# VectorE makes both halves of Q and K, and ScalarE copies the accumulated quarter one exponential sooner

## The chip, the cores and the metric

The kernel runs on one core of a Trainium2 chip. The metric is the device time of one execution in microseconds (us), as the median of several. The core's engines are TensorE (PE in the rows, PEld for its weight loads), VectorE (DVE), ScalarE (ACT), GpSimd (POOL) and SyncE (SP), which here issues the DMAs. Each works through its own list of instructions in order, and they wait for one another by semaphores.

## The reference

The input x has 8 images of 256 channels and 32x32 positions. Two attention layers with 8 heads of 32 channels come first, then a layer with one head, then a whitening of x and a colouring with the covariance of a style image. The change lies in the two layers with 8 heads. The second of them, cut to what matters (the first is the same but for names and scale):

```python
xn = ((xg - mu) * jax.lax.rsqrt(var + EPS)).reshape(b, c, t)        # 32 groups of channels
xn = xn * gn_scale[None, :, None] + gn_bias[None, :, None]
qkv = jnp.einsum('oc,bct->bot', w_qkv, xn) + b_qkv[None, :, None]
q, k, v = jnp.split(qkv.reshape(b * NUM_HEADS, 3 * (c // NUM_HEADS), t), 3, axis=1)
wts = jnp.einsum('bct,bcs->bts', q * scale, k * scale)
wts = jax.nn.softmax(wts.astype(jnp.float32), axis=-1).astype(qkv.dtype)
a = jnp.einsum('bts,bcs->bct', wts, v).reshape(b, c, t)
hh = jnp.einsum('oc,bct->bot', w_proj, a) + b_proj[None, :, None]
return (x_flat + hh).reshape(b, c, h, w)
```

## The kernel before

**Units, halves and steps.** A unit is one image of one of the two layers, so there are 16 units. Units 0 to 14 are the turns of a loop on every engine, unit 15 is written out behind it. A unit has two halves (s = 0 and 1, four heads each), and a half has 16 steps: four quarters of 256 queries by four pairs of key blocks. All engines walk the same steps, each with its own list.

**A step on TensorE.** First a burst (L701): four matmuls that write scores of the next half into `quad_ps`, from which only maxima are wanted. Then the first two of the step's four score tiles (L711), then the attend of two steps before (L723 with the values, L728 with ones for the sums), which adds into `avs_ps`, then the other two score tiles. At some steps an item follows: V in steps 2 and 3, the output projection O in steps 5 to 8 of the first half, the group statistics G in step 6 of the second half, Q in steps 9 and 10, K in steps 11 and 12, and the turned maxima T in step 13. Score tiles and items go through `ring_ps`, a ring of three banks. A tile or item may be written when the one three places before it has been read.

**A step on ScalarE.** It takes the four score tiles through an exponential (L511) into `probs`. In steps 1, 5, 9 and 13 it also copies the finished quarter, `avs_ps`, to `avs_sb` (`take_avs`, L529), which needs the attend that TensorE did in this step; the attend of the next step waits for that copy, as it begins a new quarter in the same bank. In the Q and K steps it makes the high half of Q or K (`high`, L517): the f32 item in the bank, plus a bias, rounded to f16.

**A step on VectorE.** It takes the maxima of the burst (`reduce_burst`, L856, 2048 elements a partition), and only then may TensorE write the next burst. Where ScalarE copied a quarter, it inverts the sums (`invert`: L882, L884, L886). In the Q and K steps it makes the low half (`low`, L875): the bank plus the bias, less the high half; this is what frees the bank. In steps 2 and 3 of the second half it gathers statistics of a later image (L213), and in step 3 it also copies that image's scales into `gn_norm` (`take_norm`, L908 to L910). Step 13 begins with the row maxima (L861) of the half whose last Q and K were just made, and step 13's burst of these follows.

**GpSimd** adds the two key blocks of each step's `probs` (L437, the pair sum, needed by the attend two steps later), divides the quarter by its sums (L443) and makes the low half of the result (L449).

What sets the order is the code alone: each engine's instructions are written out in the order of the steps, and a wait holds all that stands behind it on its engine.

Of the kernel before, what the change touches and what calls it, by code (L numbers as in the profile page):

```python
# [17 lines left out]
ALU = mybir.AluOpType  # L18
# [8 lines left out]
HALF = 512  # L27
# [225 lines left out]
def multi_head_layers(nc, t, x_in, w_in, vec_in):  # L253

    X, vec, eps, gmat, ident = t["X"], t["vec"], t["eps"], t["gmat"], t["ident"]
    with ExitStack() as ctx:
# [248 lines left out]
        def _(act):  # L505
# [19 lines left out]
            def take_avs(steps, z, parity):  # L525

                act.wait_ge(step_done, steps)
                act.wait_ge(att_low, z)
                nc.scalar.copy(avs_sb[parity][:], avs_ps[:]).then_inc(avs_taken, 1)  # L529
# [41 lines left out]
            def unit(u):  # L571
                last = is_last(u)
                for s in range(NG):
                    for step in range(STEPS):
                        quarter = step // KEY_PAIRS - 1
                        exponentials(u, s, step, 0)
                        if step % 4 == 3:
                            if s == 0 and quarter == 0:

                                act.wait_ge(ring_full, ring_index(u, 0, 6, HG) + 1)  # L580
                            if s == 0 and quarter == 2:

                                act.wait_ge(ring_full, ring_index(u, 0, 8, HG) + 1)
                            high_part(quarter_count(u, s, quarter), quarter % 2, s if quarter >= 0 else 1 - s,
                                      quarter % QUARTERS)
                        exponentials(u, s, step, 1)
                        exponentials(u, s, step, 2)
                        if step % 4 == 1:
                            take_avs(step_count(u, s, step - LAG), quarter_count(u, s, quarter), quarter % 2)
                        if s == 0 and step in NORM_AT and not last:  # L590
                            norm_ready(u + 1, *NORM_AT[step])
                            if step == min(NORM_AT):
                                act.wait_ge(ring_full, ring_index(u, 0, 3, HG) + 1)
                        exponentials(u, s, step, 3)
                        if s == 0 and step in NORM_AT and not last:
                            norm((u + 1) % B, u + 1, *NORM_AT[step])
                        item = item_at(s, step, last)
                        if not item:
                            continue
                        kind, i = item  # L600
                        bank, count = bank_of(s, step, HG, last), ring_index(u, s, step, HG) + 1
                        if kind == "V":
                            take_v(bank, count, 1 - s, i)
                        elif kind in "QK":
                            if kind == "Q" and i == 0:

                                act.wait_ge(stacked, u * (16 * STACK_DMAS * NG) + 16 * STACK_DMAS * (s + 2))
                                act.wait_ge(bias_taken, u + 1)
                            out = q_high[s] if kind == "Q" else k_high[s]
                            high(bank, count, out, qk_bias[:, "QK".index(kind), s:s + 1], i)  # L610
            with act.Fori(0, MHA_UNITS - 1) as u:
                unit(u)
            unit(MHA_UNITS - 1)
# [227 lines left out]
        def _(dve):  # L841
# [21 lines left out]
            def maxima_as_rows(bank, count, before):  # L863

                dve.wait_ge(ring_full, count)
                if not isinstance(before, int) or before > 0:
                    dve.wait_ge(max_stacked, before * 16)
                nc.vector.tensor_scalar(neg_max[:], bank[0:HG * JB, 0:P], -1.0 / MAX_UNIT, None,
                                        ALU.mult).then_inc(dve_free, 1)

            def low(bank, highs, high_of, low_of, bias, half):

                dve.wait_ge(high_made, highs)
                at = slice(half * HALF, (half + 1) * HALF)
                nc.vector.scalar_tensor_tensor(out=low_of[:, at], in0=bank, scalar=bias, in1=high_of[:, at],  # L875
                                               op0=ALU.add, op1=ALU.subtract).then_inc(dve_free, 1)
# [86 lines left out]
            def unit(u):  # L963
                last = is_last(u)
                after = (u + 1) % MHA_UNITS // B
                for s in range(NG):
                    for step in range(STEPS):
                        if step == BURST_STEP and not (last and s == NG - 1):
                            group_maxima(burst_count(u, s, step) - 1)
                        what = burst_of(s, step, last)  # L970
                        if what:
                            reduce_burst(burst_count(u, s, step), what[1], u * NG + (s + 2) if step == BURST_STEP else None)
                        if step % 4 == 1:
                            quarter = step // KEY_PAIRS - 1
                            invert(quarter_count(u, s, quarter), quarter % 2)
                        if s == 0 and step == BIAS_STEP and not last:
                            if not isinstance(u, int) or u > 0:
                                dve.wait_ge(high_made, high_count(u, 0, -1))
                            nc.vector.tensor_copy(qk_bias[:], vec[:, after, BQ:BK + 1, :]).then_inc(bias_taken, 1)
                        if s == 1 and step in STATS_STEPS and not last:  # L980
                            for i in range(2):
                                chunk = 2 * STATS_STEPS.index(step) + i
                                done = mha_channel_stats(nc, dve, gn, X, (u + 2) % B, chunk)
                            if step == STATS_STEPS[-1]:
                                done.then_inc(gn["stats"], 1)
                                dve.wait_ge(gn["link"], u * CHAIN_LINKS + 2 * CHAIN_LINKS)
                                take_norm((u + 2) // B)
                        item = item_at(s, step, last)
                        if not item:
                            continue  # L990
                        kind, i = item
                        bank, count = bank_of(s, step, HG, last), ring_index(u, s, step, HG) + 1
                        if kind in "QK":
                            k = "QK".index(kind)
                            low(bank, high_count(u, s, 2 * k + i), (q_high[s], k_high[s])[k], (q_low, k_low)[k],
                                qk_bias[:, k, s:s + 1], i)
                        elif kind == "O":
                            add_residual(bank, count, (u + B - 1) // B, (u + B - 1) % B, i)
                        elif kind == "T":
                            maxima_as_rows(bank, count, u * NG + (s + 1))  # L1000
                        elif kind == "G":
                            reduce_group_stats(bank, count, u + 2)
# [971 lines left out]
```

## Time and profile before

| what | before |
|---|---|
| median of 3 executions | 2956.96 us (2956.55 to 2960.1) |
| the profiled execution | 2958.99 us, span of its trace 2956.6 us |
| busy: TensorE, VectorE, ScalarE, GpSimd | 2628.1, 1971.6, 1767.9, 1727.9 us |
| mean granted TensorE clock | 0.967 |

The profiled execution is a single one; its span leaves out what lies before the first and behind the last instruction. The units run from about 110 to 2115 us of it. A busy share is an average over all stages; a wait counts for the time only where the engine that waits is the one that sets the pace there.

### The profile page before, as it was taken

How to read it: one execution, taken by the hardware profiler on the slowest of the kernel's cores; microseconds unless marked ns; L12 is line 12 of the kernel's file. 1: busy time of each engine (PE TensorE's matmuls, PEld its weight loads, DVE VectorE, ACT ScalarE, POOL GpSimd, SP SyncE). 2: the span in 40 equal slices, each digit the busy share in tenths (PEclk: the TensorE clock that was granted, in tenths of full speed). 3: DMA queues.
4: the chain of work that ended last, by engine and by line, in shares of the span. 5: the costliest groups of instructions: out<-in, count | busy, mean ns of one | idle time of the engine just before them, and what ended most of it. 6: DMA issues, size and time to landing. Idle time of an engine off the chain costs nothing. (4 is left out here: it accounts for less than half of the span.)

```text
span 2956.6 us, 71090 instructions
## 1 busy us (share of the span) xinstructions
PE 2628.1 (89%) x26258; PEld 1410.0 (48%) x26258; DVE 1971.6 (67%) x2256; ACT 1767.9 (60%) x3076; POOL 1727.9 (58%) x1146
## 2 busy tenths in 40 slices
PE   3698898999989998899998989999699999997989
PEld 1344444444444444444444444444345545553986
DVE  6777777768777677777777777685356555553434
ACT  1366676666666666677666766666455565655202
POOL 3376777777777776777777777777722333322230
PEclk8799999999999999999999999999899999998989
DMA  4001111011110101111001110101000000001432
GB/s 164 23 23 24 34 32 26 23 24 24 31 37 23 24 23 24 35 33 24 23 24 27 30 35 23 24 23 37 1 1 1 1 1 1 1 1 28 111 90 113
DMA packets 76685, 92.09 MB, mean 31 GB/s; under 512 B 14528, under 2 KB 47296, under 8 KB 75968
## 3 DMA queue, kind: packets, MB, share of 16 engines
q1 hardware_dynamic: 76352, 87.37, 11.2%
q8 instruction: 244, 4.00, 0.6%
q14 instruction: 89, 0.73, 0.1%
HBM read 28.33 MB, written 8.39 MB: 12 GB/s over the span
## 5 line engine op out<-in xcount | busy, mean ns | idle before, releaser
L437 POOL TENSOR_TENSOR pair_sum<-probs 128x1024 f32<-128x1024 f32 x512 | 1211.4, 2366 | 590.0 <-ACT probs L511 589.6
L511 ACT ACTIVATE probs<-ring_ps 128x512 f32<-128x512 f32 x2048 | 1126.9, 601 | 555.0 <-PE ring_ps L711 549.0
L856 DVE TENSOR_REDUCE part_max<-quad_ps 128x4 f32<-128x2048 f32 x512 | 1169.1, 2283 | 202.6 <-PE quad_ps L701 196.9
L711 PE MATMUL ring_ps<-q_stack,k_stack 97*128 97x256 f16 x4096 | 635.3, 278 | 5.5 <-ACT probs L511 5.5
L723 PE MATMUL avs_ps<-probs,v_keys 128*32 128x256 f32 x8224 | 561.7, 392 | 7.0 <-POOL pair_sum L437 2.4
L711 PEld LDWEIGHTS ring_ps<-q_stack,k_stack 97*128 97x128 f16 x4096 | 307.9, 98 | 376.5 <-issue 215.0
L1159 POOL TENSOR_TENSOR prob_part<-prob,prob_part 128x1024 f16<-128x1024 f32 x64 | 136.1, 2126 | 385.1 <-ACT prob_part L1219 385.1
L701 PE MATMUL quad_ps<-k_high,q_high 32*128 32x512 f16 x2048 | 209.0, 398 | 167.4 <-DVE part_max L856 127.3
L723 PEld LDWEIGHTS avs_ps<-probs,v_keys 128*32 128x32 f32 x8224 | 217.9, 110 | 213.7 <-issue 95.6
L728 PE MATMUL avs_ps<-pair_sum,ones 128*32 128x256 f32 x4112 | 319.0, 382 | 0.0
L701 PEld LDWEIGHTS quad_ps<-k_high,q_high 32*128 32x128 f16 x2048 | 52.2, 92 | 320.9 <-DVE part_max L856 228.8
L1305 PE MATMUL s_ps<-ks,qs 128*128 128x512 f16 x768 | 179.7, 385 | 13.9 <-DVE qs L1372 7.8
L728 PEld LDWEIGHTS avs_ps<-pair_sum,ones 128*32 128x32 f32 x4112 | 135.8, 112 | 91.4 <-issue 6.1
L882 DVE STREAM_TRANSPOSE turned_sum<-avs_sb 128x256 f32<-128x256 f32 x129 | 57.1, 442 | 156.5 <-ACT avs_sb L529 156.5
L1216 ACT ACTIVATE prob<-prob,s_inv_sum 128x1024 f32<-128x1024 f32 x64 | 73.5, 1149 | 120.5 <-DVE s_inv_sum L1463 120.5
L1209 ACT ACTIVATE prob<-s_ps,s_neg_max 128x1024 f32<-128x1024 f32 x64 | 71.3, 1114 | 107.4 <-DVE s_neg_max L1455 107.4
L662 PE MATMUL ring_ps<-shared,W 128*128 128x512 f16 x256 | 100.0, 391 | 35.2 <-ACT probs L511 24.8
L1305 PEld LDWEIGHTS s_ps<-ks,qs 128*128 128x128 f16 x768 | 73.9, 100 | 95.5 <-issue 17.2
L1272 PE MATMUL item_ps<-probT,vs 128*128 128x512 f16 x272 | 104.5, 384 | 0.8 <-ACT probT L1195 0.8
L1273 PE MATMUL item_ps<-probT,vs 128*128 128x512 f16 x272 | 104.2, 383 | 0.0
L1274 PE MATMUL item_ps<-probT,vs 128*128 128x512 f16 x272 | 104.2, 383 | 0.0
L1452 DVE TENSOR_REDUCE s_row_max<-s_ps 128x1 f32<-128x1024 f32 x64 | 78.1, 1220 | 36.3 <-PE s_ps L1305 36.2
(249 smaller groups left out, 3659.4 us busy)
## 6 DMA issues: line engine op xcount, KB each, us to landing
q_stack<-q_high SPq DMA_DIRECT2D x256, 64.0 KB, 2.0
k_stack<-k_high SPq DMA_DIRECT2D x256, 64.0 KB, 2.0
style<-style_in SPq DMA_DIRECT2D x16, 1024.0 KB, 10.6
X<-x_in SPq DMA_DIRECT2D x8, 1024.0 KB, 15.6
q_stack<-q_low SPq DMA_DIRECT2D x128, 64.0 KB, 2.0
k_stack<-k_low SPq DMA_DIRECT2D x128, 64.0 KB, 2.0
out<-X SPq DMA_DIRECT2D x8, 1024.0 KB, 4.0
probs<-w_in SPq DMA_DIRECT2D x2, 1024.0 KB, 8.7
```

Source lines behind the costliest of these rows:

```text
L437: nc.gpsimd.tensor_tensor(pair_sum[step % 2][:], probs_of[:, :, 0:QUARTER], probs_of[:, :, QUARTER:2 * QUARTER], ALU.add).then_inc(add_don ...
L511: nc.scalar.activation(probs[step % 4][:, g, :], bank_of(s, step, g, is_last(u)), ACT.Exp, scale=HEAD_SCALE).then_inc(act_free, 1)
L701: last = nc.tensor.matmul(quad_ps[:, g, :], q_high[s][at, i * P:(i + 1) * P], k_high[s][at, half * HALF:(half + 1) * HALF], start=True, st ...
L711: last = nc.tensor.matmul(out[:, kb * QUARTER:(kb + 1) * QUARTER], k_stack[s][0:MAX_ROW + 1, g, j * P:(j + 1) * P], q_stack[s][0:MAX_ROW + ...
L723: nc.tensor.matmul(avs_ps[at, 0:QUARTER], v_keys[s][:, 2 * pair + kb, at], probs[step % 4][:, g, kb * QUARTER:(kb + 1) * QUARTER], start=( ...
L728: last = nc.tensor.matmul(avs_ps[g * D:(g + 1) * D, QUARTER:2 * QUARTER], ones[:], pair_sum[step % 2][:, g, :], start=False, stop=(pair == ...
L856: nc.vector.reduce_max(part_max[:, :, i, half], quad_ps[:], AX.X).then_inc(quad_free, 1)
L1159: nc.gpsimd.tensor_tensor(prob_part[i % 2][1][:], prob[i % 2][:], prob_part[i % 2][0][:], ALU.subtract).then_inc(prob_low, 1)
L1272: nc.tensor.matmul(out, v1, p1, start=(jb == 0), stop=False)
L1273: nc.tensor.matmul(out, v1, p2, start=False, stop=False)
L1274: last = nc.tensor.matmul(out, v2, p1, start=False, stop=(jb == JB - 1))
L1305: last = nc.tensor.matmul(s_ps[i % 2][:, half, :], q_part[e][qx][:, k, at], k_part[e][kx][:, k, half * HALF:(half + 1) * HALF], start=(k = ...
```

## The change

`high` moves from ScalarE's list to VectorE's, where it becomes a TENSOR_SCALAR and stands directly ahead of `low`, with the waits that it had (for the stacking DMAs and the bias ahead of the first Q of a half). And in ScalarE's step the quarter is copied ahead of the third exponential and no longer behind it. The waits of TensorE and the DMAs stay as they were. The 8 high halves before the loop stay on ScalarE.

```diff
@@ ScalarE, unit @@
                         exponentials(u, s, step, 1)
-                        exponentials(u, s, step, 2)
                         if step % 4 == 1:
                             take_avs(step_count(u, s, step - LAG), quarter_count(u, s, quarter), quarter % 2)
+                        exponentials(u, s, step, 2)
...
                         if kind == "V":
                             take_v(bank, count, 1 - s, i)
-                        elif kind in "QK":
-                            if kind == "Q" and i == 0:
-
-                                act.wait_ge(stacked, u * (16 * STACK_DMAS * NG) + 16 * STACK_DMAS * (s + 2))
-                                act.wait_ge(bias_taken, u + 1)
-                            out = q_high[s] if kind == "Q" else k_high[s]
-                            high(bank, count, out, qk_bias[:, "QK".index(kind), s:s + 1], i)
@@ VectorE @@
+            def high(bank, count, high_of, bias, half):
+
+                dve.wait_ge(ring_full, count)
+                nc.vector.tensor_scalar(high_of[:, half * HALF:(half + 1) * HALF], bank, bias, None,
+                                        ALU.add).then_inc(high_made, 1)
+
@@ VectorE, unit @@
                         if kind in "QK":
                             k = "QK".index(kind)
-                            low(bank, high_count(u, s, 2 * k + i), (q_high[s], k_high[s])[k], (q_low, k_low)[k],
-                                qk_bias[:, k, s:s + 1], i)
+                            if k == 0 and i == 0:
+
+                                dve.wait_ge(stacked, u * (16 * STACK_DMAS * NG) + 16 * STACK_DMAS * (s + 2))
+                                dve.wait_ge(bias_taken, u + 1)
+                            high_of = (q_high[s], k_high[s])[k]
+                            high(bank, count, high_of, qk_bias[:, k, s:s + 1], i)
+                            low(bank, high_count(u, s, 2 * k + i), high_of, (q_low, k_low)[k], qk_bias[:, k, s:s + 1], i)
```

ScalarE in step 1 of the second half, from the second exponential on (probs1 is the buffer of this step, probs2 that of the next). Before:

```order
L511 ACTIVATE probs1<-ring_ps 128x512 [waits ring_full]
L510 REGISTER_ALU
L511 ACTIVATE probs1<-ring_ps 128x512 [waits ring_full]
L527 REGISTER_ALU
L529 COPY avs_sb1<-avs_ps 128x512 [waits att_low,step_done]
L510 REGISTER_ALU
L511 ACTIVATE probs1<-ring_ps 128x512 [waits ring_full]
L509 REGISTER_ALU
L510 REGISTER_ALU [waits step_done]
L511 ACTIVATE probs2<-ring_ps 128x512 [waits ring_full]
```

The same place of the changed kernel:

```order
L511 ACTIVATE probs1<-ring_ps 128x512 [waits ring_full]
L527 REGISTER_ALU
L529 COPY avs_sb1<-avs_ps 128x512 [waits att_low,step_done]
L510 REGISTER_ALU
L511 ACTIVATE probs1<-ring_ps 128x512 [waits ring_full]
L510 REGISTER_ALU
L511 ACTIVATE probs1<-ring_ps 128x512 [waits ring_full]
L509 REGISTER_ALU
L510 REGISTER_ALU [waits step_done]
L511 ACTIVATE probs2<-ring_ps 128x512 [waits ring_full]
```

The copy has changed places with the third exponential; its own waits are the same.

VectorE in step 9 of the second half, from the end of the inverse to the next maximum (the first Q). Before:

```order
L884 RECIPROCAL few_inv<-turned_sum 128x8 [waits inv_link]
L886 STREAM_TRANSPOSE inv_sum<-few_inv 128x256 [waits inv_link]
L873 REGISTER_ALU
L875 SCALAR_TENSOR_TENSOR q_low<-ring_ps,qk_bias,q_high1 128x512 [waits high_made]
L855 REGISTER_ALU
L856 TENSOR_REDUCE part_max<-quad_ps 128x4 [waits quad_full]
```

And in the changed kernel, where the lines of this engine have other numbers:

```order
L883 RECIPROCAL few_inv<-turned_sum 128x8 [waits inv_link]
L885 STREAM_TRANSPOSE inv_sum<-few_inv 128x256 [waits inv_link]
L996 REGISTER_ALU
L866 REGISTER_ALU [waits bias_taken,stacked]
L867 TENSOR_SCALAR q_high1<-ring_ps,qk_bias 128x512 [waits ring_full]
L872 REGISTER_ALU
L874 SCALAR_TENSOR_TENSOR q_low<-ring_ps,qk_bias,q_high1 128x512 [waits high_made]
L848 REGISTER_ALU
L849 TENSOR_REDUCE part_max<-quad_ps 128x4 [waits quad_full]
```

The high half now stands between the inverse and the low half, with the two waits ahead of it.

VectorE at the last K of the second half, into step 13. Before:

```order
L875 SCALAR_TENSOR_TENSOR k_low<-ring_ps,qk_bias,k_high1 128x512 [waits high_made]
L861 TENSOR_REDUCE row_max<-part_max 128x32 [waits quad_free]
L854 REGISTER_ALU
L855 REGISTER_ALU [waits max_made]
L856 TENSOR_REDUCE part_max<-quad_ps 128x4 [waits quad_full]
```

And in the changed kernel:

```order
L867 TENSOR_SCALAR k_high1<-ring_ps,qk_bias 128x512 [waits ring_full]
L872 REGISTER_ALU
L874 SCALAR_TENSOR_TENSOR k_low<-ring_ps,qk_bias,k_high1 128x512 [waits high_made]
L854 TENSOR_REDUCE row_max<-part_max 128x32 [waits quad_free]
L847 REGISTER_ALU
L848 REGISTER_ALU [waits max_made]
L849 TENSOR_REDUCE part_max<-quad_ps 128x4 [waits quad_full]
```

The high half stands ahead of the low half; what follows is in the same order as before.

## Rows read from the trace of the kernel before

**Rows 1.** The page, part 1: busy us, share of the span, count.

```profile
PE 2628.1 (89%) x26258; PEld 1410.0 (48%) x26258; DVE 1971.6 (67%) x2256; ACT 1767.9 (60%) x3076; POOL 1727.9 (58%) x1146
```

**Rows 2.** Waits: who for whom, us in total, times, longest.

```profile
PE quad_ps L701 <- DVE part_max L856: 127.3, 105, 5.0
...
PEld avs_ps L723 <- ACT avs_sb L529: 16.0, 45, 0.4
```

**Rows 3.** Time line, TensorE: start, us, instruction, count, [idle before, releaser].

```profile
809.91 0.61 PE L728 MATMUL avs_ps<-pair_sum,ones 128*32 128x256 f32 x8
...
815.40 0.40 PE L701 MATMUL quad_ps<-k_high,q_high 32*128 32x512 f16 x4
...
819.59 0.40 PE L701 MATMUL quad_ps<-k_high,q_high 32*128 32x512 f16 x4
...
824.14 0.40 PE L701 MATMUL quad_ps<-k_high,q_high 32*128 32x512 f16 x4 [1.64 <-DVE part_max L856]
...
831.38 0.39 PE L701 MATMUL quad_ps<-k_high,q_high 32*128 32x512 f16 x4 [0.98 <-DVE part_max L856]
...
857.82 0.39 PE L701 MATMUL quad_ps<-k_high,q_high 32*128 32x512 f16 x4 [1.15 <-DVE part_max L856]
```

**Rows 4.** Time line, ScalarE, the same half.

```profile
810.89 0.60 ACT L511 ACTIVATE probs<-ring_ps 128x512 f32<-128x512 f32 x1 [0.78 <-PE ring_ps L711]
811.38 0.58 ACT L529 COPY avs_sb<-avs_ps 128x512 f32<-128x512 f32 x1
...
815.44 0.58 ACT L522 COPY v_keys<-ring_ps 128x512 f32<-128x512 f32 x1 [0.47 <-PE ring_ps L676]
...
819.69 0.58 ACT L522 COPY v_keys<-ring_ps 128x512 f32<-128x512 f32 x1 [0.47 <-PE ring_ps L676]
...
853.75 0.69 ACT L517 ACTIVATE k_high<-ring_ps,qk_bias 128x512 f16<-128x512 f32 x1 [0.43 <-PE ring_ps L664]
```

**Rows 5.** Time line, VectorE, the same half.

```profile
812.00 0.45 DVE L882 STREAM_TRANSPOSE turned_sum<-avs_sb 128x256 f32<-128x256 f32 x1 [1.10 <-ACT avs_sb L529]
...
813.08 2.25 DVE L856 TENSOR_REDUCE part_max<-quad_ps 128x4 f32<-128x2048 f32 x1
...
816.44 2.27 DVE L856 TENSOR_REDUCE part_max<-quad_ps 128x4 f32<-128x2048 f32 x1
...
819.83 1.94 DVE L908 COPY gn_norm<-vec 128x2 f32 x1
...
829.07 2.25 DVE L856 TENSOR_REDUCE part_max<-quad_ps 128x4 f32<-128x2048 f32 x1
...
831.83 2.29 DVE L856 TENSOR_REDUCE part_max<-quad_ps 128x4 f32<-128x2048 f32 x1 [0.42 <-PE quad_ps L701]
...
840.91 0.45 DVE L882 STREAM_TRANSPOSE turned_sum<-avs_sb 128x256 f32<-128x256 f32 x1 [1.10 <-ACT avs_sb L529]
...
842.04 0.75 DVE L875 SCALAR_TENSOR_TENSOR q_low<-ring_ps,qk_bias,q_high 128x512 f16<-128x512 f32 x1
...
854.47 0.75 DVE L875 SCALAR_TENSOR_TENSOR k_low<-ring_ps,qk_bias,k_high 128x512 f16<-128x512 f32 x1 [1.19 <-ACT k_high L517]
...
858.75 0.24 DVE L868 TENSOR_SCALAR neg_max<-ring_ps 32x128 f16<-32x128 f32 x1
```

**Rows 6.** Time line, GpSimd, the same half.

```profile
819.37 2.37 POOL L437 TENSOR_TENSOR pair_sum<-probs 128x1024 f32<-128x1024 f32 x1 [0.75 <-ACT probs L511]
...
853.47 2.37 POOL L437 TENSOR_TENSOR pair_sum<-probs 128x1024 f32<-128x1024 f32 x1 [1.43 <-ACT probs L511]
...
858.11 2.37 POOL L437 TENSOR_TENSOR pair_sum<-probs 128x1024 f32<-128x1024 f32 x1 [2.11 <-ACT probs L511]
```

**Rows 7.** Groups by line and shape, VectorE: count, busy us, mean ns, idle before.

```profile
L908 DVE COPY gn_norm<-vec 128x2 f32 x15 | 29.1, 1939 | 0.0
L1887 DVE TENSOR_SCALAR X<-f_ps,style_mean 128x512 f32 x16 | 12.0, 750 | 16.1 <-PE f_ps L1796 16.1
...
L909 DVE COPY gn_norm<-vec 128x2 f32 x15 | 2.3, 155 | 0.0
```

## The prediction

> **What bounds the kernel now.** The page comes first: TensorE is busy 89% of the span [rows 1]; the others are well below it. So time is won only where TensorE stands still, and the question is who lets it stand. The list of waits names VectorE's maxima: the bursts wait 127.3 us in 105 places for a free quad_ps [rows 2]. The time lines of one middle unit then show where. In the second half of its unit loop TensorE stands 1.64 us before the burst of step 5, 0.98 before that of step 7 and 1.15 before that of step 14 [rows 3], each time until a maximum ends. On VectorE's own line the reason for the first two is in front of them: it stood idle 1.10 us until ScalarE had copied the quarter [rows 5]. The units of the loop repeat each other, so I work one out and take it 15 times (units 0 to 14; unit 15 has no statistics, no Q and no K).
>
> **Part 1: the copy moves ahead of the third exponential (steps 1, 5, 9, 13).** In step 1 of the second half the third exponential starts at 810.89 and the copy behind it at 811.38 [rows 4]. The copy needs the attend, whose last matmuls end at 809.91 + 0.61 = 810.52 [rows 3]. With the 0.04 by which the transpose follows the copy (812.00 behind 811.96) [rows 4, 5] it can start at 810.56, that is **0.82 us sooner**. It holds ScalarE for some 0.49 (the distance from 810.89 to 811.38), so the third exponential starts at 811.05, 0.16 later, and the fourth 0.3 sooner. Behind the moved copy stands only the third exponential, whose scores TensorE makes after the same attend, so nothing is blocked for long. The 0.16 is not free: the next step's second scores need the bank of the third exponential. But at that place TensorE waits for the copy today: 45 weight loads, 16.0 us, 0.36 each [rows 2]. One wait goes and one of the same order comes; I book nothing for it.
>
> VectorE's inverse (transpose, reciprocal, transpose) waits for the copy, and the next maximum is queued behind it. Follow the 0.82:
>
> Step 3. The maximum of step 2 starts at 813.08, takes 2.25 and lets the next burst go at 815.40. Where nothing holds a burst, ScalarE's copy of V starts 0.10 behind it (819.69 against 819.59); here it starts 0.04 behind (815.44) [rows 3 to 5]. TensorE stood 0.06 us there. That goes, in each half: **0.12 a unit**.
>
> Step 5. The maximum of step 3 starts at 816.44 because VectorE is late; its burst has been there since 815.40. With the inverse out of the way it follows the burst, now at 815.34, by 0.45 (831.83 behind 831.38 shows this distance), so it starts at 815.79, 0.65 sooner. The small copies into gn_norm behind it move along, from 819.83 to 819.18. The first of them is the odd row: 128x2 elements in 1.94 us, 1939 ns on average over 15, while its twin right behind takes 155 ns [rows 5, 7]. It starts inside GpSimd's pair sum (819.37 to 821.74) [rows 6] and ends 0.03 after it: VectorE's copy waits for GpSimd. The pair sum follows the exponentials and so TensorE, and moves only 0.06, to 819.31. So the copy, 0.46 behind the pair sum's start today, comes 0.13 ahead of it, and the twin, up to 0.15 further back, at worst level with it. This decides the case. If both get in ahead, some 1.8 us of waiting vanish. The maximum of step 4 then starts 0.45 behind its burst (819.53), at 819.98, and with 2.29 ends at 822.27, before TensorE comes for it (824.14 - 1.64 - 0.06 = 822.44). The whole **1.64** goes. If one copy still falls behind the pair sum, VectorE is free no sooner than today and none of the 1.64 goes. I take that they get in, because both leads are on that side.
>
> The Trainium skill, page "SBUF — State Buffer", section "Who interferes with whom", says that VectorE copies in a two-port mode and GpSimd share a pair of ports under an exclusive lock, which whoever issues first holds for the whole instruction. The 0.03 us agree; by the page any lead is enough, and the sum is the one with 1.64; a copy that comes second is (a) below.
>
> Step 7. The maximum of step 6 starts at 829.07, behind an inverse that waited in the same way, and the burst stands 0.98 for its end [rows 3, 5]. It starts 0.82 sooner; 0.16 stay. **0.82 a unit.** Step 13's copy gives nothing: VectorE is behind there in any case, with the row maximum and a burst's maximum ahead of the inverse.
>
> **Part 2: VectorE makes q_high and k_high.** 120 operations of 0.69 us (four in each half) leave ScalarE [rows 4]; TensorE does not wait for them, so nothing is booked. VectorE gets 120 TENSOR_SCALAR of 128x512 from PSUM with a scalar from memory. No row has this with an f16 output; the nearest, with f32, takes 750 ns [rows 7], and k_low, f16 from the same bank, 0.75 too [rows 5]. Bounds: 0.69, as on ScalarE, and 0.85; I take 0.75, as the form is the same. The hand-over to k_low costs 0.03 today (854.47 behind 853.75 + 0.69) and I take 0.04. VectorE is idle 1.19 ahead of k_low [rows 5], so the work has cover and only the chain from matmul to k_low grows, by 0.07. The bank of Q or K is wanted back only behind the next step's attend. The 0.07 bites at the last K of a half: k_low, row maximum, the maximum of step 13, then the burst of step 14 that stands 1.15 already [rows 3, 5]. So **minus 0.07 twice a unit** (0 to 0.17 by the bounds). The first Q of the second half is a case of its own. Its inverse starts at 840.91 and gives way to q_low at 842.04 [rows 5]; ScalarE had had Q at 842.04 - 0.03 - 0.69 = 841.32. With part 1 the inverse is through at 841.22 and the new operation starts at once. Without part 1 it would start 0.72 late: here the first part is the cover of the second.
>
> The added waits, for the stacking and the bias, end long before step 9, and only that same Q is queued behind them.
>
> **Sum.** 0.12 + 1.64 + 0.82 - 0.14 = 2.44 us a unit, times 15 = 36.6. The profiled execution took 2958.99 us (span 2956.6), 2.0 above the median of the runs, 2956.96. So 2958.99 - 36.6 = 2922 for such an execution, and 2920 against the median.
>
> **Rivals.**
> (a) A small copy still falls behind the pair sum. For it: the twin is at worst level with it. Then 0.12 + 0.82 - 0.14 = 0.80 a unit, 12 us: 2945.
> (b) The copy starts not at 810.56 but only with the scores, at 810.89. Then the third exponential is 0.49 late, the second scores behind it stand up to that, against 0.36 for the copy today, in three places a unit, up to 0.4; the inverse is 0.49 sooner, and the small copies stay behind the pair sum. 0.12 + 0.49 - 0.14 - 0.4 = 0.07 a unit: no change, 2955 to 2960. Against it: what the copy waits for is the attend, not the scores.
> (c) The other side: VectorE's new operation is held by GpSimd as gn_norm is. The last K is ready for ScalarE at 853.75, inside a pair sum of 853.47 to 855.84 [rows 4, 6]. The operation would end at 855.87 instead of 854.50, 1.37 later; 30 times that is 41 us, and with a part of it in the three Q and K steps ahead up to 100. Less the 37: 2961 to 3020, 2990 in the middle. It decides from 1.2 us a half. Against it: neg_max, also a TENSOR_SCALAR from PSUM to f16, took 0.24 us at 858.75, inside a pair sum of 858.11 to 860.48 [rows 5, 6].
> The same page of the Trainium skill counts tensor_scalar among the operations that can take the shared ports. The page "VectorE: DVE Perf Modes", section "Mode 2×_2P — use both read ports for one tensor", keeps that mode to SBUF sources; by it (c) costs nothing, and the neg_max row agrees.
>
> **How the numbers follow.** The forecast has 0.58 (2914 to 2927 by the bounds of part 2 and what is rounded), (a) 0.20 (2940 to 2949), units of both kinds mixed 0.07 (between them), (b) 0.08, (c) 0.07. The time is the forecast's, 2920. The range 2913 to 2947 holds the forecast, the mixtures and most of (a), about 0.8. A measurement of this kernel can tell about 0.2% (6 us) from no change. Faster by more: 0.58 + 0.20 + 0.07 = 0.85; within it 0.08; slower 0.07.
>
> **What the profile after would show.** Right: the copy ahead of the third exponential and 0.8 us sooner behind the attend; gn_norm's copies at about 0.15 us each; no wait before the burst of step 5, 0.1 to 0.2 before that of step 7, 1.2 before that of step 14; VectorE's new rows at 0.75, with k_low 0.04 behind. Rival (a): one gn_norm copy still near 2 us. Rival (b): the third exponential about 0.5 late. Rival (c): new rows of uneven length that end with pair sums. The forecast fails most easily in the lead of 0.13 us, which is far smaller than what it wins.

## The result, and the profile after

| | before | after |
|---|---|---|
| median | 2957.71 us (2956.55 to 2960.1, 4 runs) | 2922.2 us (2917.72 to 2924.39, 4 runs) |
| the profiled execution | 2958.99 us, span 2956.6 | 2917.72 us, span 2915.7 |
| mean granted TensorE clock | 0.967 | 0.967 |

The ratio is 0.9877 with a 95% interval of 0.986 to 0.9894: 35.5 us faster, where 37 were forecast (2920 us, range 2913 to 2947).

The page of the changed kernel, part 1, beside [rows 1], shows 63 us more on VectorE (90 of new work less 27 of the gn_norm copies' hold-up) and 79 less on ScalarE, while TensorE does the same work in a shorter span:

```profile
PE 2625.6 (90%) x26258; PEld 1404.1 (48%) x26258; DVE 2034.8 (70%) x2376; ACT 1689.0 (58%) x2956; POOL 1727.3 (59%) x1146
```

Its waits (who for whom, us in total, times, longest), beside [rows 2]. The bursts wait 35.5 us less for a maximum, in 15 places fewer. The attend's wait for the copy has left the list. What took its place is TensorE's wait for an exponential, at its weight loads, which was 126.2 us in 328 places before and is 10.0 us more now (what that costs is below):

```profile
PEld ring_ps L704 <- ACT probs L511: 136.2, 340, 0.8
...
PE quad_ps L694 <- DVE part_max L849: 91.8, 90, 5.4
```

TensorE's time line in the second half of the same unit, from the attend of step 1 on, answers to [rows 3]. The four bursts behind one another are those of steps 3, 4, 5 and 7, and the last is that of step 14. No wait stands before step 5, 0.16 before step 7 (0.98 before), 1.22 before step 14 (1.15 before):

```profile
800.07 0.61 PE L721 MATMUL avs_ps<-pair_sum,ones 128*32 128x256 f32 x8
...
805.53 0.40 PE L694 MATMUL quad_ps<-k_high,q_high 32*128 32x512 f16 x4
...
809.72 0.39 PE L694 MATMUL quad_ps<-k_high,q_high 32*128 32x512 f16 x4
...
812.57 0.39 PE L694 MATMUL quad_ps<-k_high,q_high 32*128 32x512 f16 x4
...
819.02 0.39 PE L694 MATMUL quad_ps<-k_high,q_high 32*128 32x512 f16 x4 [0.16 <-DVE part_max L849]
...
845.53 0.40 PE L694 MATMUL quad_ps<-k_high,q_high 32*128 32x512 f16 x4 [1.22 <-DVE part_max L849]
```

ScalarE in step 1, beside [rows 4]. The copy starts at 800.75, 0.07 behind the attend's end (800.07 + 0.61), where it was 0.86 behind it; the third exponential now follows it, in the row of four:

```profile
800.75 0.58 ACT L529 COPY avs_sb<-avs_ps 128x512 f32<-128x512 f32 x1 [0.49 <-PE avs_ps L721]
801.23 2.07 ACT L511 ACTIVATE probs<-ring_ps 128x512 f32<-128x512 f32 x4
```

VectorE and then GpSimd in steps 3 and 4, beside [rows 5, 6]. The two copies into gn_norm start 0.13 and 0.07 ahead of the pair sum and take 0.15 and 0.16, and the maximum of step 4 finds VectorE idle:

```profile
809.38 0.15 DVE L907 COPY gn_norm<-vec 128x2 f32 x1
809.44 0.16 DVE L908 COPY gn_norm<-vec 128x2 f32 x1
809.51 0.14 DVE L909 COPY gn_norm<-eps 128x1 f32 x1
810.17 2.29 DVE L849 TENSOR_REDUCE part_max<-quad_ps 128x4 f32<-128x2048 f32 x1 [0.51 <-PE quad_ps L694]
```

```profile
809.51 2.37 POOL L437 TENSOR_TENSOR pair_sum<-probs 128x1024 f32<-128x1024 f32 x1 [1.00 <-ACT probs L511]
```

VectorE's groups by shape, beside [rows 7]: the new operations, and the first copy at 150 ns instead of 1939, in all 15 units.

```profile
L867 DVE TENSOR_SCALAR k_high<-ring_ps,qk_bias 128x512 f16<-128x512 f32 x60 | 45.0, 751 | 24.5 <-PE ring_ps L657 24.5
L867 DVE TENSOR_SCALAR q_high<-ring_ps,qk_bias 128x512 f16<-128x512 f32 x60 | 45.0, 750 | 40.2 <-PE ring_ps L657 39.7
...
L907 DVE COPY gn_norm<-vec 128x2 f32 x15 | 2.3, 150 | 0.0
```

**Where the time came from.** The clearest measure is the distance between two marks on TensorE that every unit has: the turned maxima T of step 13 in the first and in the second half. Between them lie the first half's step 14 and the second half up to step 13. It was 58.78 us and is 56.33, alike in every unit to 0.01 from the second on (58.92 in the first unit before). Split at the bursts, the intervals that differ by more than 0.01 are these:

| interval on TensorE | before | after | difference | the prediction's term |
|---|---|---|---|---|
| T to burst 14 (first half) | 1.42 | 1.49 | +0.07 | +0.07 (part 2) |
| burst 2 to 3 | 4.40 | 4.37 | -0.03 | -0.06 |
| burst 4 to 5 | 4.55 | 2.85 | -1.70 | -1.64 |
| burst 6 to 7 | 4.39 | 3.61 | -0.78 | -0.82 |

They sum to -2.44 us, 15 times 36.6. The other distance, from T of a second half to T of the next first half, holds the rest of the change, and there it costs time. T to burst 14 grows by 0.07 again, and burst 2 to 3 of the first half goes from 4.39 to 4.45, 0.06 longer where 0.06 less was forecast. A whole unit is therefore 2.31 us shorter, not 2.44; that the distance alone gives the prediction's 2.44 is chance, as it holds only one of the two halves' steps 3 and 14. 15 units make 34.7. Unit 15, for which nothing was booked, gains 2.3: 0.77 in its first half (57.14 to 56.37) and 1.51 from there to its last attend (59.13 to 57.62). That makes 37.0.

The reason is the wait that took the copy's place. The attend of step 2 begins 1.01 us behind its burst before, in both halves of every unit, and 1.05 (second half) and 1.13 (first half) after. The burst of step 3 no longer waits for a maximum, as forecast, but it has lost 0.04 or 0.12 on the way. TensorE's weight loads in the first half, before at the attend (first row) and after at the scores behind the third exponential (second row), show the two waits:

```profile
875.47 0.59 PEld L723 LDWEIGHTS avs_ps<-probs,v_keys 128*32 128x32 f32 x16 [0.35 <-ACT avs_sb L529]
...
863.08 0.11 PEld L704 LDWEIGHTS ring_ps<-q_stack,k_stack 97*128 97x128 f16 x2 [0.37 <-ACT probs L511]
```

The distance across the turn also holds the turn of the unit loop. It is not alike from unit to unit: 65.8 to 69.2 before (mean of 14: 67.63) and 65.8 to 69.1 after (67.73). This scatter is larger than the change's small terms, and e6 and e8 are about it.

### The profile page after: what moved, and what is told of

Same layout as the page of the kernel before. It is cut to its first block and busy times, and to the rows that moved or that the text cites. A ratio compares the mean times of both kernels' runs of the same rounds, so it can differ in the third digit from the quotient of the medians.

```text
span 2915.7 us, 71090 instructions
## 1 busy us (share of the span) xinstructions
PE 2625.6 (90%) x26258; PEld 1404.1 (48%) x26258; DVE 2034.8 (70%) x2376; ACT 1689.0 (58%) x2956; POOL 1727.3 (59%) x1146
## 5 line engine op out<-in xcount | busy, mean ns | idle before, releaser
L511 ACT ACTIVATE probs<-ring_ps 128x512 f32<-128x512 f32 x2048 | 1112.0, 601 | 600.1 <-PE ring_ps L704 595.8
L704 PE MATMUL ring_ps<-q_stack,k_stack 97*128 97x256 f16 x4096 | 642.7, 278 | 7.7 <-ACT probs L511 5.9
L529 ACT COPY avs_sb<-avs_ps 128x512 f32<-128x512 f32 x129 | 75.8, 588 | 66.0 <-PE avs_ps L721 66.0
```

Source lines behind the costliest of these rows:

```text
L511: nc.scalar.activation(probs[step % 4][:, g, :], bank_of(s, step, g, is_last(u)), ACT.Exp, scale=HEAD_SCALE).then_inc(act_free, 1)
L704: last = nc.tensor.matmul(out[:, kb * QUARTER:(kb + 1) * QUARTER], k_stack[s][0:MAX_ROW + 1, g, j * P:(j + 1) * P], q_stack[s][0:MAX_ROW + ...
```

## The experiments

Each time is a median with the ratio to the kernel before on the same chip (2955.56 us for the first four, 2957.12 for the others). "T to T" is the distance above, and "across the turn" the mean of the other one.

| kernel | time, us | ratio, 95% interval | T to T | across the turn |
|---|---|---|---|---|
| e1_copy_alone | 2911.32 | 0.9848, 0.9832 to 0.9865 | 56.27 | 67.58 |
| e2_high_alone | 2968.65 | 1.004, 1.0027 to 1.0053 | 59.24 | 68.06 |
| e3_late_norm | 2941.02 | 0.9955, 0.9939 to 0.9972 | 58.04 | 67.20 |
| e4_norm_no_lock | 2911.76 | 0.985, 0.983 to 0.9871 | 57.06 | 66.23 |
| e5_late_norm_little | 2921.09 | one run | 56.33 | 67.91 |
| e6_stack_later | 2924.85 | 0.9889, 0.9872 to 0.9905 | 56.33 | 67.97 |
| e7_best | 2870.32 | 0.9704, 0.9688 to 0.972 | 55.92 | 65.11 |
| e8_best_three | 2836.4 | 0.9595, 0.9574 to 0.9616 | 55.92 to 56.08 | 65.36 (four turns) |

### e1: the copy alone

The kernel before with part 1 only:

```diff
                         exponentials(u, s, step, 1)
-                        exponentials(u, s, step, 2)
                         if step % 4 == 1:
                             take_avs(...)
+                        exponentials(u, s, step, 2)
```

> The quarter is copied ahead of the third exponential; ScalarE keeps making q_high and k_high. Theory (the copy wins everything, the moved high halves only cost 0.07 us twice a unit): about 38 us under the kernel before, 2919 to 2920, or 2 us under the changed kernel. The second half from its first-half T item to its own T item takes 56.27 us (58.78 before, 56.34 in the changed kernel); the burst of step 14 waits 1.15 again; the copies into gn_norm take 0.15 each. Rival (the high halves on VectorE win a part, as ScalarE gets 0.69 us free in each Q and K step): 10 us or more slower than the changed kernel, 2932 or above.

T to T fell by 2.51, and TensorE's bursts of steps 7 and 14 in this kernel wait 0.16 and 1.15:

```profile
817.44 0.39 PE L701 MATMUL quad_ps<-k_high,q_high 32*128 32x512 f16 x4 [0.16 <-DVE part_max L856]
...
843.87 0.40 PE L701 MATMUL quad_ps<-k_high,q_high 32*128 32x512 f16 x4 [1.15 <-DVE part_max L856]
```

So the whole gain is part 1's, and part 2 costs its 0.07 at each step 14. The 4.45 us from burst 2 to 3 of the first half are here too, so that loss is also part 1's. The median is 11 us below that of the changed kernel, of which 2 are worked out. The two ratios' intervals touch at 0.986 to 0.9865 and the profiled executions differ by 3.9 us, so most of the 11 is not resolved; what is left lies outside T to T.

### e2: the high halves alone

The kernel before with part 2 only: `high` on VectorE ahead of `low`, with its two waits, and the copy still behind the third exponential.

```diff
+                            high_of = (q_high[s], k_high[s])[k]
+                            high(bank, count, high_of, qk_bias[:, k, s:s + 1], i)
+                            low(bank, high_count(u, s, 2 * k + i), high_of, (q_low, k_low)[k], qk_bias[:, k, s:s + 1], i)
```

> VectorE makes q_high and k_high; the copy stays behind the third exponential. Theory: slower than before by 0.07 twice a unit and by the first Q of the second half, whose high half has to stand behind the inverse, 0.72 us late, of which the cover takes about 0.3: 0.14 + 0.4 = 0.55 a unit, 8 us, about 2966. In the trace q_high of that step starts about 1.17 us behind the transpose, the wait before the burst of step 5 is 1.64 as before, and one gn_norm copy takes 1.94. Rival (the two parts are independent, high costs only 0.07 twice a unit): 2 us slower, 2960, not to be told from no change.

Slower by 0.4%, 13 us; T to T grew by 0.46, which is 7 of them, and the rest lies mostly across the turn. VectorE at the first Q of the second half: the inverse waits for the late copy, and high, low and the maximum queue behind it.

```profile
847.42 0.45 DVE L881 STREAM_TRANSPOSE turned_sum<-avs_sb 128x256 f32<-128x256 f32 x1 [1.10 <-ACT avs_sb L529]
...
848.51 0.71 DVE L867 TENSOR_SCALAR q_high<-ring_ps,qk_bias 128x512 f16<-128x512 f32 x1
849.25 0.75 DVE L874 SCALAR_TENSOR_TENSOR q_low<-ring_ps,qk_bias,q_high 128x512 f16<-128x512 f32 x1
849.92 2.28 DVE L849 TENSOR_REDUCE part_max<-quad_ps 128x4 f32<-128x2048 f32 x1
```

TensorE's burst of step 11 then waits for the maximum of step 10, as it does in neither of the two kernels compared; the interval before it is 4.53 instead of 4.14:

```profile
852.26 0.40 PE L694 MATMUL quad_ps<-k_high,q_high 32*128 32x512 f16 x4 [0.29 <-DVE part_max L849]
```

Of the 0.46, 0.39 is here and 0.07 at step 14. Part 1 is the cover of this Q, as the prediction had it, and part 2 by itself loses.

### e3: the small copies made late

The changed kernel with two maxima over 128 elements (0.27 us each, their results unused) ahead of the copies into gn_norm, which puts the copies behind the start of the pair sum:

```diff
+                                for i in range(2):
+                                    nc.vector.reduce_max(credit[:, 5 + i:6 + i], gmat[:, 0:P], AX.X)
```

> The changed kernel with two small maxima over 128 elements (about 0.2 us each) ahead of the copies into gn_norm in VectorE's list, so that these start some 0.4 us later than now, 0.27 behind the start of GpSimd's pair sum and no longer 0.13 ahead. Nothing else is changed. Theory (the copy is locked out while the pair sum runs): the first copy takes about 2.1 us, ending with the pair sum, the wait before the burst of step 5 is back at about 1.6 us, and the kernel is 15 x 1.6 = 24 us slower than the changed one, about 2945. Rival (the copy was slow for another reason, or the win of step 5 comes from the earlier chain as such): the copies stay at 0.15, the delay of 0.4 is covered by the wait for the burst, and the time stays near 2921.

VectorE, GpSimd and TensorE in steps 3 to 5 of this kernel:

```profile
814.92 2.15 DVE L907 COPY gn_norm<-vec 128x2 f32 x1
816.98 0.16 DVE L908 COPY gn_norm<-vec 128x2 f32 x1
```

```profile
814.67 2.36 POOL L437 TENSOR_TENSOR pair_sum<-probs 128x1024 f32<-128x1024 f32 x1 [1.01 <-ACT probs L511]
```

```profile
819.45 0.39 PE L694 MATMUL quad_ps<-k_high,q_high 32*128 32x512 f16 x4 [1.65 <-DVE part_max L849]
```

A copy that starts 0.25 behind the pair sum lasts until 0.03 after it (817.07 against 817.04), and the wait of step 5 is back at 1.65. T to T is 1.71 longer. The time is 18.8 us above the changed kernel's where 15 times 1.71 is 25.7; across the turn this kernel happened to be 0.5 shorter, 14 times.

### e4: the kernel before, with the small copies written as maxima

```diff
-                nc.vector.tensor_copy(gn["norm"][:, 0:2], vec[:, layer, GAMMA, :])
-                nc.vector.tensor_copy(gn["norm"][:, 2:4], vec[:, layer, BETA, :])
+                nc.vector.reduce_max(gn["norm"][:, 0:2], vec[:, layer, GAMMA, :].unsqueeze(2), AX.X)
+                nc.vector.reduce_max(gn["norm"][:, 2:4], vec[:, layer, BETA, :].unsqueeze(2), AX.X)
```

A maximum over one element is that element. Neither part of the change is in this kernel.

> The kernel before, with the two copies of two columns into gn_norm written as maxima over an axis of one element, which give the same numbers; nothing is moved. Theory (the copy as a form is what GpSimd locks out): the same two columns take about 0.15 us at the same place inside the pair sum, the wait before the burst of step 5 goes from 1.64 to 0, the waits before those of steps 7 and 14 stay at 0.98 and 1.15, and the time falls by 15 x 1.64 = 25 us to about 2933. Rival (any VectorE operation that reads and writes these tiles inside the pair sum waits for it): 1.9 us again and no change, 2957.

VectorE and GpSimd in step 3, and then VectorE's group over all units. The same two elements are moved in the middle of the pair sum's stretch (803.98 to 806.35) at 137 ns:

```profile
804.44 0.14 DVE L908 TENSOR_REDUCE gn_norm<-vec 128x2 f32 x1
804.49 0.14 DVE L909 TENSOR_REDUCE gn_norm<-vec 128x2 f32 x1
804.55 0.14 DVE L910 COPY gn_norm<-eps 128x1 f32 x1
```

```profile
803.98 2.37 POOL L437 TENSOR_TENSOR pair_sum<-probs 128x1024 f32<-128x1024 f32 x1 [0.74 <-ACT probs L511]
```

```profile
L908 DVE TENSOR_REDUCE gn_norm<-vec 128x2 f32 x15 | 2.0, 137 | 0.0
```

T to T fell by 1.72, the one term of step 5 and no other: the bursts of steps 7 and 14 still wait 0.99 and 1.15. So that term is the hold-up of this copy, and neither the earlier copy of the quarter nor the high halves is needed for it. The Trainium skill, page "SBUF — State Buffer", section "Who interferes with whom", says that on trn2 tensor_reduce has no two-port mode and never contends with GpSimd. The 137 ns agree. The third row is still a copy, of one element, and it too takes 0.14 inside the pair sum, in all 15 units: not every copy waits.

The time fell by 44 us, though, 18 more than 15 times 1.72. In the trace they lie across the turn, which is 1.40 shorter on average, 14 times: 65.5 to 65.9 in 10 of 14 units, as in one unit of 14 of the kernel before. What differs there is the clock, below; why it fell less often in this kernel stays open.

### e5: the lead halved

The changed kernel with one maximum over 16 elements ahead of the copies:

```diff
+                                nc.vector.reduce_max(credit[:, 5:6], gmat[:, 0:16], AX.X)
```

> The changed kernel with one small maximum over 16 elements (some 0.08 us) ahead of the copies into gn_norm: the first copy then starts about 0.05 ahead of GpSimd's pair sum and its twin about level with it or behind. Theory (whoever is first holds the way for its whole instruction, so any lead is enough): the first copy still takes 0.15; if the twin falls behind, the twin takes 2.3 us and the wait of 1.6 us before the burst of step 5 is back, if it does not, nothing changes. Rival (the copy needs to be through before the pair sum begins): the first copy takes 2.4 us itself.

VectorE and GpSimd in step 3. The first copy leads by 0.06. The second starts 0.01 behind the pair sum's recorded start and still takes 0.16, and it is the pair sum that is longer, 2.39 instead of 2.37:

```profile
807.15 0.15 DVE L907 COPY gn_norm<-vec 128x2 f32 x1
807.22 0.16 DVE L908 COPY gn_norm<-vec 128x2 f32 x1
```

```profile
807.21 2.39 POOL L437 TENSOR_TENSOR pair_sum<-probs 128x1024 f32<-128x1024 f32 x1 [1.01 <-ACT probs L511]
```

T to T is unchanged. The lead of 0.13 on which the forecast hung has therefore at least 0.07 to spare, and in all 15 units the twin gets in too, up to 0.012 behind the pair sum's recorded start. But such a start is no safe one: ahead of the loop the same twin begins 0.001 behind a MEMSET of GpSimd, takes 1.00 us and ends 0.02 after it. Recorded starts this close do not tell who waits.

### e6: the stacking DMAs later

The turn of the loop is the stretch that scattered. TensorE stands there before the burst of step 0, and the list of waits names a stacking DMA. Here SyncE issues the second half's DMAs two steps later:

```diff
-                sp.wait_ge(act_free, act_count(u, 1, STEPS - 1, HG - 1))
+                sp.wait_ge(act_free, act_count(u + 1, 0, 1, HG - 1))
                 stack_group(1)
```

> The changed kernel, but SyncE stacks the second group of Q and K (24 DMAs of 64 KB) only after step 1 of the next unit and no longer right behind step 15, that is, no longer while the engines go back to the head of their loops. Theory (these DMAs stand in the way of the instructions that the engines fetch there): TensorE's idle time at the turn of the loop falls from about 3 us to 2 or less, and the lower clock behind it goes in most units: 1 to 3 us a unit, 15 to 40 us, 2880 to 2905. Rival (the turn costs what it costs): idle times and clock as in the changed kernel, 2917 to 2925.

TensorE at the turn in the changed kernel (first) and in this one:

```profile
848.96 0.39 PE L694 MATMUL quad_ps<-k_high,q_high 32*128 32x512 f16 x4 [0.52 <-DVE part_max L849]
855.03 0.61 PE L694 MATMUL quad_ps<-k_high,q_high 32*128 32x512 f16 x4 [3.16 <-DMA q_stack<-q_high]
859.43 0.39 PE L694 MATMUL quad_ps<-k_high,q_high 32*128 32x512 f16 x4
```

```profile
847.93 0.39 PE L694 MATMUL quad_ps<-k_high,q_high 32*128 32x512 f16 x4 [0.52 <-DVE part_max L849]
853.74 0.40 PE L694 MATMUL quad_ps<-k_high,q_high 32*128 32x512 f16 x4 [2.90 <-issue]
858.21 0.39 PE L694 MATMUL quad_ps<-k_high,q_high 32*128 32x512 f16 x4
```

The DMAs are gone from the turn and TensorE stands as before, 2.90 us; the next interval is 4.47 where 2.85 is usual. The theory that the DMAs hold up the turn falls: the name in the wait list was only that of the last event.

### e7: the parts put together by what they are worth

Part 1 kept, the high halves back on ScalarE, gn_norm as maxima as in e4, and two waits more taken out. GpSimd makes the second part of `shared` one pair sum earlier, and VectorE takes the row maxima right behind the last maximum that they need, at the end of step 12 and no longer behind k_low:

```diff
                     for step in range(STEPS):
+                        if not last and s == 0 and step == 8:
+                            split_h(u + 1, SPLIT_AT[step])
                         add_pair(u, s, step)
...
-                        if s == 0 and step in SPLIT_AT:
+                        if s == 0 and step == 6:
                             split_h(u + 1, SPLIT_AT[step])
@@ VectorE @@
-                        if step == BURST_STEP and not (last and s == NG - 1):
-                            group_maxima(burst_count(u, s, step) - 1)
                         what = burst_of(s, step, last)
...
                             reduce_burst(...)
+                        if step == BURST_STEP - 1 and not (last and s == NG - 1):
+                            group_maxima(burst_count(u, s, step))
```

> ScalarE keeps q_high and k_high, the copy of the quarter is early, the gn_norm copies are written as maxima over one element, GpSimd makes the second low part of h ahead of the pair sum of step 8 (it waits there anyway), and VectorE makes the row maxima directly behind the maximum of step 12, ahead of the last k_low. Theory (each wait of TensorE is what the row in front of it says): the wait of 1.66 before the first Q goes, those before the bursts of step 14 fall from 1.15 to 0.8, and the way from the T item of the first half to that of the second takes 55.9 us: 1.66 + 0.66 + 0.07 a unit less than with the copy alone, 15 x 2.4 = 36 us, 2875 to 2885. Rival (another wait takes their place at once): less than half of that, above 2893.

The first Q of a first half waited 1.66 us for GpSimd in each unit of the changed kernel (first row) and does not in this one (second row: that wait in total), and the burst of step 14 waits 0.81 instead of 1.22 (third):

```profile
895.44 0.39 PE L655 MATMUL ring_ps<-shared,W 128*128 128x512 f16 x1 [1.66 <-POOL shared L424]
```

```profile
PE ring_ps L664 <- POOL shared L424: 10.4, 1, 10.4
```

```profile
825.45 0.39 PE L703 MATMUL quad_ps<-k_high,q_high 32*128 32x512 f16 x4 [0.81 <-DVE part_max L858]
```

2870.32 us, 87 below before and 5 under the expected range; the interval with the first Q shrank by 1.83 us, more than the 1.66 that TensorE was seen to wait.

### e8: e7 with three units in a turn of the loop

```diff
-            with pe.Fori(0, MHA_UNITS - 1) as u:
-                unit(u)
+            with pe.Fori(0, (MHA_UNITS - 1) // 3) as turn:
+                for i in range(3):
+                    unit(turn * 3 + i)
```

The same on the other engines; the work is that of e7.

> The kernel of the run before with three units in a turn of the loop, so that there are 4 turns back in place of 14; the units are the same. Theory (going back costs TensorE about 2.9 us of standing and, in most turns, about 1.6 us of the lower clock behind it): 10 turns less save 30 to 45 us, 2835 to 2850, and TensorE goes from step 15 to step 0 without a wait inside a turn. Rival (the longer code is fetched just as slowly where it is not a turn): the same waits stand at other places and the time stays within 10 us of the run before.

TensorE's bursts of steps 15 and 0 where a turn ends (first two rows, then the burst of step 1), and of steps 15, 0 and 1 between two units inside a turn (last three):

```profile
813.32 0.40 PE L708 MATMUL quad_ps<-k_high,q_high 32*128 32x512 f16 x4 [0.66 <-DVE part_max L864]
818.82 0.40 PE L708 MATMUL quad_ps<-k_high,q_high 32*128 32x512 f16 x4 [2.58 <-issue]
822.99 0.61 PE L708 MATMUL quad_ps<-k_high,q_high 32*128 32x512 f16 x4
...
878.48 0.40 PE L708 MATMUL quad_ps<-k_high,q_high 32*128 32x512 f16 x4 [0.52 <-DVE part_max L864]
881.33 0.39 PE L708 MATMUL quad_ps<-k_high,q_high 32*128 32x512 f16 x4
884.17 0.39 PE L708 MATMUL quad_ps<-k_high,q_high 32*128 32x512 f16 x4
```

Inside a turn the 2.58 us are not there, and the distance that spans it is 60.96 in all ten places, against 65.1 to 65.6 at the turns. 2836.4 us: the best version, 4% below before.

## Why the prediction was right, and where its terms were off

**The copy.** In the second half it came 0.79 us sooner, not 0.82: it follows the attend by 0.07 where 0.04 was taken from another pair of engines. In the first half it follows by 0.14; why is open. **Step 5** gave 1.70, a little more than the 1.64 of the recorded idle time. **Step 7** gave 0.78, not 0.82, with 0.16 left as said.

**Step 3 is the step that failed.** The 0.06 that the burst waited for a maximum did go, in each half. But the prediction booked nothing for the wait that takes the copy's place, and that one costs 0.04 in the second half and 0.12 in the first, as shown above. The place forecast to win 0.12 us a unit loses about 0.03. The list of waits misled here: of the 0.36 us of idle time at each of the 45 weight loads, 0.21 is still there in both halves of the changed kernel, where the attend waits for no copy. Over 15 units that is 2.3 us too much in the sum. The total agrees so closely by luck: unit 15, booked at nothing, gave 2.3.

**The lead of 0.13** was the step on which the case hung, and it was measured as worked out: 809.38 against 809.51. e3 shows what it decides. The twin was not level with the pair sum, as feared, but 0.07 ahead, since it starts 0.06 behind the first copy and not 0.15. The price of rival (a), 2945, was near: e3 took 2941.

**Part 2.** 0.75 us each and 0.04 to k_low as taken (829.75 behind 828.96 + 0.75 in the same unit); 0.07 at step 14, twice a unit, seen in both directions by e1 and e2. Rival (c) is refuted by the 120 rows of 750 and 751 ns: the last k_high of the unit shown starts at 841.39, inside a pair sum of 841.12 to 843.49, and takes 0.75. The prediction called the first Q 0.72 late without part 1, and did not say what TensorE would pay for that; e2 gives 0.39.

**Rival (b)** is refuted by the copy's own row: it waits for the attend, not for the scores.

**What else the prediction did not see.** Unit 15 has no Q and no K, but it has the copies, and the earlier copy is worth 2.3 us there; e1, which has only part 1, shows nearly the same (56.30 and 57.72), e4, which lacks it, none of it (57.14 and 59.13). And the prediction took the profiled execution as one that repeats to 2 us. The two profiled ones differ by 41.3 us and the medians by 35.5. Of the 41.3, T to T holds 36.9 and unit 15 2.3, the distances across the turn took 1.5 more, and 2.9 lie ahead of the first T and behind unit 15, where nothing was changed. What lies behind unit 15 takes 841.8 to 846.4 us in the ten kernels, for the same work.

## What to carry to other kernels

Where a row of a few elements takes as long as another engine's operation and ends with it, ask what the two share, and then who starts first: here 0.13 us of lead was worth 1.7 us a unit, and another form of the same copy is worth as much without any lead. Split a change of two parts: one of these was worth all of the gain, and the other cost a little, and would have cost more without the first. Where a wait moves from one place to another, work out both: the idle time in a list of waits is not what TensorE loses there. And look at what repeats once a unit between the stages, as a turn of the loop, before shaving waits inside them.

## What the runs showed of the hardware

**A copy of two elements is held until GpSimd's operation ends.** It ended 0.03 us after the pair sum in e3 (where it took 2.15 us) as in the kernel before (1.94), and did not wait when it started first. The copy of 128x4 into qk_bias, in the first halves, also ends 0.02 to 0.03 after an operation of GpSimd in both kernels, at 0.44 and 0.25 us. The maxima of e4, its copy of one element, and the new TENSOR_SCALAR from PSUM did not wait.

**A turn of the loop costs TensorE 2.3 to 3.2 us of standing still**, and in most units more behind it: the step that follows takes 3.8 to 5.2 us where 2.85 is usual. The stretches show the granted clock in the column before the last two. In the changed kernel it is 1.00 before the turn and 0.61 behind it, between its two levels (1.2 and 2.4 GHz) and nearer to the lower. In e4 (second) it stayed at 1.00 behind the same turn, and the step took 2.85:

```profile
849.00:851.80 2.80, 2.80 (x36) 1.35 (x36) 2.29 (x1) 1.84 (x5) 2.30 (x1) 1.00 0.07 12
855.00:859.40 4.40, 4.37 (x36) 1.84 (x36) 2.29 (x1) 1.17 (x3) 0.27 (x1) 0.61 0.36 85
```

```profile
849.60:852.40 2.80, 2.80 (x36) 1.38 (x36) 2.29 (x1) 1.16 (x3) 0.86 (x1) 1.00 0.34 79
```

The step behind the turn takes 2.85 at one turn of 14 in the kernel before, at three in the changed one and at ten in e4. TensorE had stood 3.16 us ahead of the first of these two stretches and 2.53 ahead of the second, but 3.19 was also followed by 2.85 (once in the changed kernel) and 2.52 by 4.42 (once in e7), so the standing time alone does not settle it.

e8 shows that the standing belongs to the turn of the loop and e6 that the stacking DMAs are not its cause. The Trainium skill, page "Runtime: NRT & Kernel Launch", section "Instruction fetch mechanics", says that a taken branch to a place outside the instructions at hand has to fetch them first, and stalls. The trace agrees so far that the wait is there at a turn and not between units written one behind the other. It shows one thing more. In the changed kernel TensorE stands from 851.87 to 855.03 at the turn above, and the DMA view from 851.40 to 853.40 has a packet of a queue that it calls "instruction" (queue, kind: packets, MB, share):

```profile
q8 instruction: 1, 0.02, 5.7%
```

At each of the 14 turns of this kernel such a packet of 16 KB lands 1.7 to 1.9 us before the first burst. The shortest standing, 2.48 us, goes with a packet of 0.98 us, and the longest, 3.19, with one of 1.77. That speaks for the fetch, but the profile does not say for which engine the packet is, and no run takes it away.
